# Routing to experts on one core: each expert's first block waits for the scatters that counts name, and the last group's routing stands apart from the scatters

## Chip, cores and metric

The kernel runs on one core of a Trainium2 chip. Times are device microseconds of that core; less is better. TensorE (PE), VectorE (DVE), ScalarE (ACT), GpSimd (POOL) and SyncE (SP) each run their own instruction stream in program order and meet through semaphores.

## Reference

Two layers on 32 sequences of 128 tokens with 128 channels, so 4096 tokens. Layer 0 is a gated causal attention with 8 heads and a group norm, then a mixture of 8 experts of which each token takes 2. Layer 1 is a cross attention with 16 heads and a small MLP.

```python
x = x + _L0_xattn_ref(_layernorm(x), ctx_1024, ctx_1024, ...)     # x1 in the kernel
x = x + _L0_ffn_ref(_layernorm(x), gate_w, w1, w2)                # x2
x = x + _L1_xattn_ref(_layernorm(x), ctx_1024, ctx_1024, ...)
x = x + _L1_ffn_ref(_layernorm(x), ...)

def _L0_ffn_ref(hidden_states, gate_w, w1, w2):       # 8 experts, 128 -> 512 -> 128
    gate_logits = x @ gate_w
    top_vals, top_idx = jax.lax.top_k(gate_logits, 2)
    top_w = jax.nn.softmax(top_vals, axis=1)
    combine = jnp.einsum('tke,tk->te', one_hot(top_idx, 8), top_w)
    h = jax.nn.relu(jnp.einsum('td,edf->etf', x, w1))
    expert_out = jnp.einsum('etf,efd->etd', h, w2)
    return jnp.einsum('etd,te->td', expert_out, combine)
```

## The kernel before

The work goes through three stages, each written as a loop of steps per engine, so the order of instructions on every engine is fixed by hand.

**Token stage.** Eight groups of 4 sequences (512 tokens, `NG` = 8, groups 0 to 7) run through a pipeline whose period is 8 steps. For a group g it ends with: the head norm on VectorE in four parts (`head_norm`, with `squares` and `head_rstd` on ScalarE), the affine step and the residual on POOL (`affine`, `residual0`; this gives `x1`), moments on VectorE (`moments1`), `rsqrt(1, g)` on POOL, `normalise1` on ScalarE (gives `xh2`), a transpose and the gate logits on TensorE (`tokens2`, `logits`), the choice of two experts on VectorE (`choose`), ranks by matmuls on TensorE (`rank`), and slots on VectorE (`slots`). The slot of a row is the start of its expert's region plus how many rows that expert got before, so an expert's rows fill its region in order of groups. Then POOL scatters the group's rows into the DRAM buffer `routed`: 8 indirect DMAs of 128 rows (`send(g, k)`), 64 in all, counted by the semaphores `sent`. They are spread between POOL's other steps, one a step of the loop.

**Expert stage.** 23 blocks (`NB`) of 512 rows. Blocks 0 to 7 are the first 512 rows of experts 0 to 7, at fixed places. Blocks 8 to 22 are further rows; which expert and place they have is computed on VectorE (`block_table`) and read by SP into registers. For a block SP loads w1, w2 and the rows (`load_block`); ScalarE and POOL split the weights into a rounded high part and a remainder (`weight_high`, `weight_low`); TensorE turns the rows (`tokens`), does four inner and four outer steps of three matmuls each (`up`, `down`; a step is numbered u = 4 * block + c) and turns the result back; ScalarE and VectorE evict (`inner_high`, `inner_low`), and VectorE copies the result (`expert_rows`). Before block 0's rows are loaded, SP fills the 512 rows behind each expert's last row with zeros (`fill_tails`, places read from `tails`) and waits for these fills and for all scatters:

```python
                if i == 0:
                    fill_tails()
                    sp.wait_ge(tails_filled, 16 * E0)
                    for n in range(2):
                        sp.wait_ge(sent[n].sem, sent[n].at(NG // 2 - 1))
```

Between the stages TensorE also joins w_v and w_o of layer 1 (`turn_weights(2, ..)`, `join(1, ..)`), with `joined_high` on ScalarE and `joined_low` on VectorE, and `fold_mlp` prepares the MLP's weights.

**Attention stage.** Layer 1 for each group; POOL gathers each token's two expert rows (`fetch`) and combines them. The first group's gathers run beside blocks 11 and later.

## Time and profile before

| | us |
|---|---|
| median of 3 runs (lowest, highest) | 1033.16 (1019.36, 1034.05) |
| the profiled execution: its time, its span | 1030.25, 1028.4 |
| TensorE busy | 894.4 (87%) |
| VectorE busy | 658.1 (64%) |
| ScalarE busy | 586.1 (57%) |
| POOL busy | 480.1 (47%) |
| mean granted clock of TensorE | 0.859 of full |

All durations below are from the profiled execution, which took 1030.25 us; the span from its first to its last instruction is 1028.4 us. The busy share is a mean over stages: the token stage ends at about 240 us, the expert stage runs from about 317 to 470 us, the attention stage from there to the end.

### The profile page before, as it was taken

To read this page: it belongs to the slowest core of one execution; us is meant where nothing else is said; L and a number is where in the kernel's file an instruction comes from. 1 tells how busy PE (TensorE), PEld (TensorE's weight loads), DVE (VectorE), ACT (ScalarE), POOL (GpSimd) and SP (SyncE) were. 2 spreads that over 40 slices of the span, in tenths; PEclk is the share of its full clock that TensorE was granted. 3 is DMA by queue.
4 is the path that set the end of the run, shared out by engine and by line. 5 is a ranking of instruction groups with operands and counts; after the bars stand their busy time and mean duration, and the time that the engine had idled before them with its cause. 6 is when DMAs were issued, how large, how long until landed. Compare 5 with 4: busy or idle time off the path is not lost.

```text
span 1028.4 us, 16995 instructions
## 1 busy us (share of the span) xinstructions
PE 894.4 (87%) x5322; PEld 672.6 (65%) x5322; DVE 658.1 (64%) x1631; ACT 586.1 (57%) x1868; POOL 480.1 (47%) x521
## 2 busy tenths in 40 slices
PE   4999999994136999998999999999999999999965
PEld 3445545542125888885888787787878778788752
DVE  4456777765243666665878777686777776777740
ACT  3556655542114666664566666667667666676632
POOL 4224666655433435560646536365364653643220
PEclk9666656555556999998999999999999999999985
DMA  5000110110123565541000010010000100000000
GB/s 137 12 11 23 37 42 30 42 39 24 41 105 108 164 185 171 175 136 44 29 1 19 4 29 14 2 37 6 17 25 2 34 9 6 27 2 11 1 11 11
DMA packets 50344, 46.82 MB, mean 46 GB/s; under 512 B 8128, under 2 KB 37840, under 8 KB 50256
## 3 DMA queue, kind: packets, MB, share of 16 engines
q1 hardware_dynamic: 46160, 37.34, 12.2%
q0 software_dynamic: 4096, 8.40, 2.7%
q8 instruction: 44, 0.72, 0.3%
q14 instruction: 44, 0.36, 0.1%
HBM read 31.04 MB, written 14.68 MB: 44 GB/s over the span
## 4 chain that ended last, share of the span: by engine, by line
PE 63%; issue 10%; POOL 9%; ACT 9%; DVE 8%; DMA 1%; SPq 0%; ACTq 0%; POOLq 0%; DVEq 0%
PE bank L1680 8%; PE bank L1343 8%; PE bank L1337 6%; PE bank L1339 6%; PE bank L1338 6%; PE pair L1337 4%; PE pair L1339 4%; PE pair L1338 4%; PE bank L1432 3%; POOL routed L523 3%; ACT fzone L653 3%; PE pair L1444 3%; PE bank L1455 2%; ACT fzone L877 2%; ACT rzone L870 2%
## 5 line engine op out<-in xcount | busy, mean ns | idle before, releaser
L599 POOL TENSOR_TENSOR fzone<-fzone 128x512 f32<-128x512 f32 x128 | 133.1, 1040 | 240.1 <-DVE fzone L1252 239.8
L1343 PE MATMUL bank<-ident,fzone 128*128 128x128 f32 x888 | 146.1, 291 | 79.6 <-ACT fzone L653 41.9
L877 ACT ACTIVATE fzone<-pair,fzone 128x128 f32<-128x128 f32 x512 | 180.5, 371 | 15.2 <-DVE fzone L1248 15.2
L1343 PEld LDWEIGHTS bank<-ident,fzone 128*128 128x128 f32 x888 | 111.1, 150 | 104.6 <-ACT fzone L653 44.8
L870 ACT ACTIVATE rzone<-bank 128x512 fp32r<-128x512 f32 x128 | 76.5, 597 | 142.9 <-PE bank L1339 142.9
L1680 PEld LDWEIGHTS bank<-fzone 128*128 128x128 f32 x1024 | 130.0, 191 | 18.6 <-issue 6.7
L1261 DVE TENSOR_TENSOR rzone<-bank,rzone 128x512 fp32r<-128x512 f32 x128 | 88.1, 689 | 81.8 <-ACT rzone L870 81.7
L1680 PE MATMUL bank<-fzone 128*128 128x128 f32 x1024 | 136.8, 276 | 1.0 <-DVE fzone L1257 1.0
L877 ACT ACTIVATION_READ_ACCUMULATOR fzone<-pair,fzone 128x1 f32 x512 | 108.5, 212 | 0.0
L523 POOL DMA_INDIRECT routed<-fzone,idx x64 | 64.3, 1004 | 85.7 <-issue 77.8
L1257 DVE COPY fzone<-bank 128x512 f32<-128x512 f32 x128 | 87.3, 682 | 22.0 <-PE bank L1343 21.2
L1220 DVE SCALAR_TENSOR_TENSOR rzone<-bank,rzone 128x512 fp32r<-128x512 f32 x92 | 63.5, 690 | 57.8 <-ACT rzone L845 57.7
L1337 PE MATMUL pair<-rzone 128*128 128x512 f32 x220 | 98.7, 449 | 0.2 <-DVE rzone L1261 0.2
L1248 DVE TENSOR_REDUCE fzone<-pair 128x4 f32<-128x512 f32 x128 | 87.9, 687 | 1.1 <-PE pair L1339 0.4
L1017 DVE TENSOR_TENSOR fzone<-pair,fzone 128x512 f32<-128x512 f32 x64 | 44.1, 689 | 68.3 <-ACT fzone L712 48.1
L1267 DVE COPY fzone<-bank 128x512 f32<-128x512 f32 x128 | 87.0, 680 | 0.0
L1339 PE MATMUL pair<-rzone 128*128 128x512 f32 x220 | 86.7, 394 | 0.0
L1338 PE MATMUL pair<-rzone 128*128 128x512 f32 x220 | 86.3, 392 | 0.0
L1444 PE MATMUL pair<-fzone 32*128 32x256 f32 x256 | 81.3, 625 | 3.0 <-DVE fzone L1017 3.0
L845 ACT ACTIVATE rzone<-bank 128x512 fp32r<-128x512 f32 x92 | 55.0, 598 | 41.7 <-PE bank L1339 41.2
L569 POOL DMA_INDIRECT fzone<-yout,gidx x64 | 64.0, 1000 | 29.5 <-issue 14.1
L712 ACT ACTIVATE fzone<-bank 128x512 f32<-128x512 f32 x64 | 38.0, 593 | 40.9 <-PE bank L1432 40.4
(269 smaller groups left out, 1917.8 us busy)
## 6 DMA issues: line engine op xcount, KB each, us to landing
fzone<-in_L_ffn_w_dram SPq DMA_DIRECT2D x46, 256.0 KB, 3.0
fzone<-routed SPq DMA_DIRECT2D x23, 256.0 KB, 4.0
yout<-fzone SPq DMA_DIRECT2D x23, 256.0 KB, 4.0
fzone<-in_ctx_dram SPq DMA_DIRECT2D x16, 256.0 KB, 3.0
routed<-fzone SPq DMA_DIRECT2D x9, 256.0 KB, 2.1
fzone<-in_x_dram SPq DMA_DIRECT2D x8, 256.0 KB, 3.0
out_dram<-fzone SPq DMA_DIRECT2D x8, 256.0 KB, 2.4
routed<-fzone,idx POOLq DMA_INDIRECT x64, 2.3
```

The costliest lines, as they stand in the source:

```text
L523: gp.indirect_dma_start(out=routed, out_offset=bass.IndirectOffsetOnAxis(ap=idx[:, g % 2, k:k + 1], axis=0), in_=xh2[g % 2][:, k % G, :], ...
L599: gp.tensor_tensor(pr[K % 3], pr[K % 3], pm[K % 4][:, 2, :].unsqueeze(2).to_broadcast([P, HQ, P]), ALU.mult).then_inc(p_ready.sem, 1)
L870: sc.activation(uh[n // HQ % 2][:, n % HQ, :], ring("key", n)[:, :], ACT.Copy).then_inc(uh_ready.sem, 1)
L877: last = sc.activation(pr[K % 3][:, i, :], ABANK[K % 2][:, P * i:P * i + P], ACT.Exp, bias=m[:, 0, i:i + 1], accum_out=m[:, 1, i:i + 1])
L1248: v.reduce_max(pm[K % 4][:, 0, :], heads4(ABANK[K % 2]), AX, negate=True).then_inc(a_max.sem, 1)
L1261: v.tensor_tensor(ul[n // HQ % 2][:, n % HQ, :], ring("key", n)[:, :], uh[n // HQ % 2][:, n % HQ, :], ALU.subtract).then_inc(ring_free, 1)
L1337: pe.matmul(o, lh, rh, start=start, stop=False)
L1338: pe.matmul(o, lh, rl, start=False, stop=False)
L1339: return pe.matmul(o, ll, rh, start=False, stop=stop)
L1343: last = pe.transpose(dst[:, P * b:P * b + P], src[:, b, :], ident[:])
L1444: last = pe.matmul(pair[:, i, 0:2 * P], cT[g % 2][part, b, :], qm[g % 2][part, b].rearrange("p h i -> p (h i)"), start=True, stop=True)
L1680: last = pe.matmul(HACC[:, P * b:P * b + P], pts[K % 2][:, i, :], vv[K % 5][:, i, :], start=(K % NK == 0 and i == 0), stop=(qd == 3 and i ...
```

## The change

- **Waits by counts.** After the slots of group 5, `sends_needed` on VectorE compares for each expert its rows after six groups and after five groups with 512, and writes semaphore values to `need`. The load of rows of blocks 0 to 7 waits for the scatters of groups 0 to 4, plus those of group 5 if the expert had under 512 rows after five groups, plus the last two groups' if it had under 512 after six. SP reads two values a block into registers. All other fills and scatters are waited for at block 8.
- **Zero rows.** The first 512 rows of each region are filled with zeros early in the token stage (`prefill`, eight more DMAs of 256 KB), ahead of the first scatter. The tails are filled behind max(last row, 512), two after each of the loads of blocks 1 to 4.
- **The last groups.** The loops of all engines end with t = 7, and what is left of groups 5 to 7 is written out in an order of its own, the joins of w_v and w_o in between. The affine step and residual of group 7 go from POOL to VectorE (`affine_last`). `xh2`, `idx` and `sent` are threefold. On POOL the 24 scatters of groups 5 to 7 have only two `rsqrt` between them.
- **The first eight blocks.** The weights' remainders go from POOL to VectorE, the copy of the result from VectorE to ScalarE. `block_table` is cut into nine parts, one at step c = 3 of each of the blocks 0 to 8.
- Rows and weights of a block have semaphores of their own (`r_in`, `w_in`).

```diff
@@ SP: the fills and waits
-            def fill_tails():
-                sp.wait_ge(tails_ready, 1)
-                for e in range(E0):
+            def fill_tails(i):
+                if i == 0:
+                    sp.wait_ge(tails_ready, 1)
+                for e in (2 * i, 2 * i + 1):
...
+            def first_rows_sent(i):
+                if i == 0:
+                    sp.wait_ge(need_ready, 1)
+                all_but_last, fifth = (nc.sync.value_load(need[0:1, n, i:i + 1], min_val=sent[0].at(1 - n),
+                                                          max_val=sent[0].at(2 - n)) for n in range(2))
+                sp.wait_ge(sent[0].sem, all_but_last)
+                sp.wait_ge(sent[1].sem, all_but_last)
+                sp.wait_ge(sent[2].sem, fifth)
...
                 if i == E0:
                     sp.wait_ge(table_ready, 1)
-                    sp.wait_ge(spare_filled, 16)
+                    sp.wait_ge(tails_filled, 16 * E0)
+                    for g in range(NG - 3, NG):
+                        sp.wait_ge(sent[g % 3].sem, sent[g % 3].at(g // 3))
...
-                if i == 0:
-                    fill_tails()
-                    sp.wait_ge(tails_filled, 16 * E0)
-                    for n in range(2):
-                        sp.wait_ge(sent[n].sem, sent[n].at(NG // 2 - 1))
-                sp.dma_start(xs[i % 2], rows.rearrange("o (p c) d -> p (o c) d", p=P)).then_inc(s, 16)
+                if i < E0:
+                    first_rows_sent(i)
+                sp.dma_start(xs[i % 2], rows.rearrange("o (p c) d -> p (o c) d", p=P)).then_inc(r_in[i % 2].sem, 16)
...
             for i in range(NB + 4):
                 if i < NB:
                     load_block(i)
+                if 1 <= i <= E0 // 2:
+                    fill_tails(i - 1)
@@ POOL, behind its loop
+            residual0(NG - 2)
+            send(NG - 4, SLOTS - 1)
+            rsqrt(1, NG - 2)
+            for k in range(4):
+                send(NG - 3, k)
+            rsqrt(1, NG - 1)
+            for k in range(4, SLOTS):
+                send(NG - 3, k)
+            for g in (NG - 2, NG - 1):
+                for k in range(SLOTS):
+                    send(g, k)
@@ ScalarE, behind its loop
+            head_outputs(NG - 1, G - 1)
+            top_weight(NG - 3)
+            head_rows(NG - 1, G - 1)
+            for half in range(2):
+                turned_weights(2, half)
+            normalise1(NG - 2)
+            squares(NG - 1)
+            tokens2(NG - 2)
+            head_rstd(NG - 1)
+            logits(NG - 2)
+            for i in range(4):
+                joined_high(1, i)
+            top_weight(NG - 2)
+            normalise1(NG - 1)
+            tokens2(NG - 1)
             weight_high(0)
+            weight_high2(0)
+            logits(NG - 1)
+            top_weight(NG - 1)
             tokens_high(0)
@@ VectorE
+            def affine_last(g):
...
+                la.link(v.tensor_tensor(hb, hb, row(gnw), ALU.mult))
+                la.link(v.tensor_tensor(hb, hb, row(gnb), ALU.add))
+                la.end()
+                v.tensor_tensor(x1[:, g], hb, x0[g % 4], ALU.add).then_inc(x1_ready.sem, 1)
+            def sends_needed():
+                nd.begin(0)
+                v.scalar_tensor_tensor(short[:, 0], count[(NG - 2) % 2], -float(T), region0, ALU.add, ALU.is_lt)
+                nd.link(v.scalar_tensor_tensor(short[:, 1], count[(NG - 3) % 2], -float(T), region0, ALU.add, ALU.is_lt))
+                nd.end()
+                for n in range(2):
+                    last = v.tensor_scalar(need[0:1, n, :], short[0:1, n], float(sent[0].per), float(sent[0].at(1 - n)),
+                                           ALU.mult, ALU.add)
+                last.then_inc(need_ready, 1)
...
+                if part == 0:
+                    tab.begin(0)
+                    v.tensor_scalar(first512, region0, float(T), None, ALU.add)
+                    tab.link(v.tensor_tensor(n_e, total, region0, ALU.subtract))
+                    v.tensor_tensor(tails, total, first512, ALU.max).then_inc(tails_ready, 1)
...
+            moments1(NG - 2)
+            slots(NG - 3)
+            head_norm(NG - 1, 0)
+            head_norm(NG - 1, 1)
+            choose(NG - 3, 1)
+            head_norm(NG - 1, 2)
+            sends_needed()
+            head_norm(NG - 1, 3)
+            affine_last(NG - 1)
+            moments1(NG - 1)
+            choose(NG - 2, 0)
+            joined_low(1, 0)
+            slots(NG - 2)
+            choose(NG - 2, 1)
+            for i in range(1, 4):
+                joined_low(1, i)
+            fold_mlp()
+            choose(NG - 1, 0)
+            weight_low(0)
+            slots(NG - 1)
+            weight_low2(0)
...
                 if u < FC * NB:
                     inner_low(u)
-                if c == 1 and i >= 2:
+                if u == 0:
+                    choose(NG - 1, 1)
+                    fold_last()
+                if c == 2 and i + 1 < E0:
+                    weight_low(i + 1)
+                if c == 0 and 1 <= i < E0:
+                    weight_low2(i)
+                if c == 3 and i <= E0:
+                    block_table(i)
+                if c == 1 and i >= E0 + 2:
                     expert_rows(i - 2)
@@ TensorE, behind its loop
+            outputs(SLOTS * NG - 1)
+            rank(NG - 3)
+            turn_outputs(NG - 1, G - 1)
+            for half in range(2):
+                turn_weights(2, half)
+            tokens2(NG - 2)
+            logits(NG - 2)
+            for i in range(4):
+                join(1, i)
+            rank(NG - 2)
+            tokens2(NG - 1)
+            logits(NG - 1)
...
+            rank(NG - 1)
```

SP's queue between the token stage and block 2, before. L403 and L404 load a block's two weights, L410 its rows, and each group from L382 to L383 reads one place into a register and fills one tail:

```order
L403 DMA fzone<-in_L_ffn_w_dram 128x512 [waits x1_ready]
L404 DMA fzone<-in_L_ffn_w_dram 128x4x128
L382 TENSOR_LOAD fzone [waits tails_ready]
L382 ISA x2
L383 ISA
L383 DMA routed<-fzone 128x512
...
L410 DMA fzone<-routed 128x512 [waits sent1,sent0,tails_filled]
L403 DMA fzone<-in_L_ffn_w_dram 128x512
L404 DMA fzone<-in_L_ffn_w_dram 128x4x128
L410 DMA fzone<-routed 128x512
```

The same place on SP after the change: L424 and L425 are the weights, L428 the rows, L398 the two reads of `need`, L391 and L392 a fill:

```order
L428 DMA fzone<-routed 128x512 [waits sent2,sent1,sent0]
L391 TENSOR_LOAD fzone [waits tails_ready]
L391 ISA x2
L392 ISA
L392 DMA routed<-fzone 128x512
...
L424 DMA fzone<-in_L0_ffn_w1_dram 128x512 [waits xs_turned,wl_ready,r_in0,w_in0]
L425 DMA fzone<-in_L0_ffn_w2_dram 128x4x128
L398 TENSOR_LOAD fzone
L398 ISA x2
L398 TENSOR_LOAD fzone
L398 ISA x2
L428 DMA fzone<-routed 128x512 [waits sent2,sent1,sent0]
```

The first row there is the load of block 1's rows. The wait for `tails_ready` has moved from ahead of block 0's rows to between the loads of block 1 and block 2.

POOL behind the residual of group 6, before. L523 is a scatter, L484 to L490 an `rsqrt`, L512 to L518 the affine step and residual of group 7:

```order
L518 TENSOR_TENSOR x<-fzone 128x512 [waits pool_gn]
L523 DMA routed<-fzone,idx 37376x128
L523 DMA routed<-fzone,idx 37376x128 [waits slot_ready]
L523 DMA routed<-fzone,idx 37376x128
L484 TENSOR_TENSOR rstd<-mv,small 128x4 [waits xh2_ready,ln_var1]
...
L523 DMA routed<-fzone,idx 37376x128 x5
L512 TENSOR_TENSOR fzone<-fzone 128x512 [waits hn_scaled]
L514 TENSOR_TENSOR fzone<-fzone 128x512 [waits pool_gn]
L518 TENSOR_TENSOR x<-fzone 128x512 [waits pool_gn]
L523 DMA routed<-fzone,idx 37376x128
```

And after the change, from the same residual on (L545 is a scatter, L504 the start of an `rsqrt`):

```order
L538 TENSOR_TENSOR x<-fzone 128x512 [waits gn_affine]
L545 DMA routed<-fzone,idx 37376x128
L504 TENSOR_TENSOR rstd<-mv,small 128x4 [waits xh2_ready,ln_var1]
...
L545 DMA routed<-fzone,idx 37376x128 [waits slot_ready]
L545 DMA routed<-fzone,idx 37376x128 x3
L504 TENSOR_TENSOR rstd<-mv,small 128x4 [waits xh2_ready,ln_var1]
...
L545 DMA routed<-fzone,idx 37376x128 x4
L545 DMA routed<-fzone,idx 37376x128 [waits slot_ready]
L545 DMA routed<-fzone,idx 37376x128 x7
```

The first `rsqrt` (group 6) now stands two scatters earlier, the second (group 7) behind four scatters of group 5, and group 7's affine step is gone from POOL.

VectorE at the start of block 0 after the change. L1335 is a token remainder, L1339 an inner remainder of a step, L1301 and L1307 weight remainders, L1187 to L1189 part 0 of the table:

```order
L1339 SCALAR_TENSOR_TENSOR rzone<-bank,rzone 128x512 [waits hh_ready]
L1301 TENSOR_TENSOR rzone<-fzone,rzone 128x512 [waits wh_ready]
L1339 SCALAR_TENSOR_TENSOR rzone<-bank,rzone 128x512 [waits hh_ready]
L1187 TENSOR_SCALAR fzone<-fzone 128x8
L1188 TENSOR_TENSOR fzone<-fzone 128x8
L1189 TENSOR_TENSOR fzone<-fzone 128x8 [waits dve_table]
L1339 SCALAR_TENSOR_TENSOR rzone<-bank,rzone 128x512 [waits hh_ready]
L1307 TENSOR_TENSOR rzone<-fzone,rzone 128x512 [waits wh_ready]
```

The value that SP's first fill waits for now comes behind the inner remainders of steps 2 and 3 of block 0; in before it came ahead of the joins, with no block begun.

## Rows read from the trace of the kernel before

**Rows 1.** Stretches: window, its length, busy us of each engine, clock, DMA

```profile
core 0: us, PE busy (x) PEld busy (x) DVE busy (x) ACT busy (x) POOL busy (x), PEclk, DMA share, GB/s
205.00:241.00 36.00, 31.83 (x180) 14.79 (x180) 22.26 (x85) 13.47 (x36) 20.33 (x21) 0.50 0.12 33
241.00:316.00 75.00, 15.14 (x83) 12.76 (x83) 25.45 (x131) 10.03 (x24) 31.01 (x36) 0.52 0.18 61
...
319.00:372.00 53.00, 52.62 (x248) 43.20 (x249) 30.35 (x47) 34.69 (x65) 21.48 (x17) 0.94 0.53 159
```

**Rows 2.** Waits, 241 to 317 us: total us, times, longest

```profile
PE bank L1343 <- ACT fzone L653: 26.4, 2, 17.8
...
PE bank L1343 <- DMA fzone<-routed: 20.8, 1, 20.8
```

**Rows 3.** POOL in order of time: start, duration, line, operation, idle before

```profile
239.72 1.13 POOL L518 TENSOR_TENSOR x<-fzone 128x512 f32<-128x512 f32 x1
241.00 1.02 POOL L523 DMA_INDIRECT routed<-fzone,idx  x1 [0.15 <-issue]
...
249.23 0.20 POOL L490 TENSOR_TENSOR nbias<-nbias,small 128x4 f32<-128x4 f32 x1
...
258.01 0.96 POOL L523 DMA_INDIRECT routed<-fzone,idx  x1 [1.78 <-issue]
...
292.39 0.98 POOL L523 DMA_INDIRECT routed<-fzone,idx  x1 [2.17 <-issue]
```

**Rows 4.** VectorE in order of time

```profile
253.55 0.69 DVE L1038 TENSOR_REDUCE fzone<-fzone 128x32 f32<-128x512 f32 x1 [6.08 <-ACT fzone L728]
...
256.48 0.69 DVE L1047 TENSOR_TENSOR fzone<-fzone 128x512 f32<-128x512 f32 x1
...
265.26 0.87 DVE L979 BATCH_NORM_STATS2 stats<-x 128x6 f32<-128x128 f32 x4 [4.31 <-POOL x L518]
...
325.99 0.69 DVE L1220 SCALAR_TENSOR_TENSOR rzone<-bank,rzone 128x512 fp32r<-128x512 f32 x1 [0.37 <-ACT rzone L845]
```

**Rows 5.** ScalarE in order of time

```profile
275.45 1.65 ACT L653 ACTIVATE fzone<-x,nbias,rstd 128x128 f32<-128x128 f32 x4 [17.55 <-POOL nbias L490]
...
291.02 0.60 ACT L647 ACTIVATE wvo_h<-bank 128x512 fp32r<-128x512 f32 x1 [0.37 <-PE bank L1385]
```

**Rows 6.** TensorE in order of time (L1385 a join, L1343 a turn, L1337 a matmul)

```profile
285.90 2.45 PE L1385 MATMUL pair<-fzone 64*128 64x128 f32 x13 [0.69 <-ACT fzone L643]
...
319.20 0.80 PE L1337 MATMUL bank<-rzone 128*128 128x512 f32 x1 [1.41 <-DVE rzone L1216]
...
327.91 0.60 PE L1343 MATMUL bank<-ident,fzone 128*128 128x128 f32 x4
...
347.02 0.60 PE L1343 MATMUL bank<-ident,fzone 128*128 128x128 f32 x4
...
366.47 0.65 PE L1343 MATMUL bank<-ident,fzone 128*128 128x128 f32 x4 [0.18 <-DMA fzone<-routed]
```

**Rows 7.** SP in order of time: fills; weights and rows of block 5

```profile
286.20 8.56 SPq L383 DMA_DIRECT2D routed<-fzone  x8
...
340.24 0.33 SPq L403 DMA_DIRECT2D fzone<-in_L_ffn_w_dram  x1
...
341.09 0.51 SPq L410 DMA_DIRECT2D fzone<-routed  x1
```

**Rows 8.** Stretches between the expert and attention stages, columns as in rows 1

```profile
468.00:472.00 4.00, 1.44 (x9) 0.84 (x8) 1.03 (x2) 1.56 (x4) 0.00 (x0) 0.96 0.36 131
472.00:476.00 4.00, 3.03 (x8) 2.20 (x9) 1.47 (x3) 2.36 (x6) 1.05 (x1) 0.50 0.30 86
```

**Rows 9.** The chain that ended last, in order of time: start, us, what

```profile
311.66 2.24 DMA routed<-fzone,idx
...
320.00 0.43 PE bank L1338
...
326.25 0.23 PE bank L1338
```

**Rows 10.** The page's DMA issues: count, KB each, us to landing

```profile
fzone<-routed SPq DMA_DIRECT2D x23, 256.0 KB, 4.0
```

209 lines of the change are left out of this document (115 added, 94 removed).

## Prediction

> **What bounds the kernel now.** I read the stretches first, then the waits inside the one that stands out, then the engines' rows in order of time. Three stretches matter [rows 1]. While the token stage runs (205 to 241 us) TensorE is busy 31.8 of 36 us, at the half clock. While blocks of experts run (319 to 372 us) it is busy 52.6 of 53 us. Between them lie 75 us (241 to 316) in which TensorE works 15.1. Nothing in that hole is TensorE's own: it stands there 26.4 us for the normalised tokens of the last two groups, which ScalarE in turn gets late from POOL [rows 5], and then 20.8 us for block 0's rows [rows 2].
>
> POOL's rows tell why [rows 3]. A scatter is 0.96 us busy after 1.78 us in which the engine waits for nothing that the profile shows, a pitch of 2.74. Small POOL steps stand in the same queue: the affine and residual of group 7, whose input is there at 256.48 + 0.69 = 257.2, end only at 265.2; its moments on VectorE waited 4.31 us for that and start at 265.26 [rows 4]; its rsqrt is queued behind more scatters, so ScalarE normalises it at 275.45 after 17.55 us of waiting [rows 5]. The last of the 64 scatters starts at 311.66 and lands 2.24 us later [rows 9]; SP has waited for it, and only then loads block 0's rows. The first expert matmul is at 319.20 [rows 6]. So the hole is set by POOL's scatter queue, in two ways: steps queued in it, and a wait for its end.
>
> **What the counts make of the first blocks.** Each expert's first block needs its first 512 rows. I worked the routing out from the reference's own inputs: after five groups (0 to 4) the eight experts have 594, 681, 688, 640, 580, 621, 580 and 736 rows. All are over 512, so both tests in `sends_needed` come out false for every expert, and all eight first blocks wait for the scatters of groups 0 to 4 alone. Group 4's last one starts at 241.00 us in before [rows 3]. This wait is then long over, and what sets block 0 is the routing chain of group 7, which the new order puts ahead of block 0 on TensorE, ScalarE and VectorE.
>
> **The routing chain after the change.** I start from x1 of group 6, ready at 239.72 + 1.13 = 240.9 in before [rows 3]; up to there the order is nearly the same. VectorE: moments of group 6 (1.3 us, 0.87 of it as in [rows 4]), the slots of group 5 (1.0), then the head norm of group 7. In before that norm stalls 6.08 us, because ScalarE's squares stand behind the normalisation of group 6, which waits for POOL [rows 4]. POOL's rsqrt of group 6 now comes right behind the scatter of 241.00 instead of two scatters later, so it ends at about 244.5 instead of 249.23 + 0.20 [rows 3]. ScalarE reaches that normalisation after turning w_v, at about 246.3, and the norm of group 7 ends near 252.1. The affine and residual are now three VectorE operations of 0.69 us (its 128x512 price, [rows 4]), so x1 of group 7 is ready at 254.3 instead of 265.2, and its moments at 255.6.
>
> POOL reaches the rsqrt of group 7 after four scatters of group 5 (244.9, then 3 x 2.74, end 254.1): it waits until 255.7 and ends at 257.5. Normalise 1.65 to 259.4 [rows 5], turn 1.1, copy 0.6, the two high halves of block 0's weights 1.2 (its load is issued at about 254.4), logits to 263.4. Beside this lie the joins of w_o: they took 5.7 us in before, from 285.90 on TensorE to the end of ScalarE's last copy at 291.62 [rows 5, 6], and fit between 251.8 and 257.7. VectorE: the choice of group 6 with its slots, four join remainders and the fold end at about 263.4; the choice of group 7 takes 1.9 to 265.4. The ranks of group 7 (0.3) and turning block 0's rows (1.1) follow on TensorE, VectorE does two weight remainders and slots (2.4) and the token remainder, and the first expert matmul comes at 268.6. That is 319.2 - 268.6 = **50.6 us earlier**. These steps are all priced from rows of the same operations; the sum may be off by 3 us either way, as many of them could swap which ends last.
>
> **The wait that the change adds.** SP's queue is in program order. The tails were filled ahead of block 0's rows; now the first two fills stand between the loads of block 1 and block 2, and wait for `tails_ready`. That comes from part 0 of the table, which VectorE does only after the inner remainder of step 3 (u = 3). Everything behind it on SP waits: both weights and the rows of block 2, for which TensorE and ScalarE wait. In before, the remainder of step 3 ends 7.5 us after the first expert matmul (325.99 + 0.69 - 319.20, [rows 4]); a weight remainder (0.69) and three small operations now stand in front, partly in idle time, so `tails_ready` comes at +8.5. SP's eight pairs of a register load and a fill took 8.56 us, a pitch of (8.56 - 0.33) / 7 = 1.18 us, of which 0.33 is the DMA: so 0.85 for a register load. Two fills take 2.4 us, the two weight DMAs 0.85 (340.24 to 341.09, [rows 7]), the two new register loads of `need` 1.3 to 1.7. The rows of block 2 are issued at +13.2 and land about 4.0 us later (the median of the 23 such loads, [rows 10]), at +17.2. In before TensorE turned block 2's rows at 327.91, which is +8.7 [rows 6]. So TensorE stands **8.5 us** there. Bounds: 5 (the table part earlier by 1, a landing of 2.4) and 11 (a landing stretched by the weights, fills and scatters in flight). I take 8.5, the sum from the nearest rows.
>
> After it the clock is low again. Behind the thin stretch at 468 to 472 us (1.4 us busy in 4) the granted clock is 0.50 of full, the lower of its two levels, for the next 4 us [rows 8]; block 0 began in the same way, with 0.43 us for a matmul that takes 0.23 later [rows 9], until 325. Fourteen such matmuls make **2.8 us** (0 if the clock stays).
>
> **The pitch of the first eight blocks.** In before TensorE turned block 2's rows at 327.91 and block 8's at 366.47 [rows 6], 38.56 us for six blocks or 6.43 each, nearly without waiting. Now VectorE has two weight remainders (1.4 us) in place of one copy (0.7), and a part of the table, 0.6 to 1.4. It was busy 30.4 of 53 us there and ScalarE 34.7 [rows 1], so both have over 2 us free in each block, and I take these as hidden, as well as ScalarE's new copy (0.6). What doesn't hide is on SP: the second weight remainder of block i comes about 1.0 us later than POOL did it, and the two register loads push the rows by 1.3. The slack of the row load was about 2.0 (issued 341.09, +4.0, turned at 347.02, [rows 6, 7]), so each pitch grows by some 0.4, to 6.8: **+2.3 us** over six blocks. Bounds: 0, and 1.2 a block (7 us) if the copy or the table parts don't hide.
>
> **Block 8 and the scatters.** Block 8's rows need everything. By the sum TensorE turns them at 366.47 - 37.0 = 329.5, and SP can issue block 8 from about 323. POOL's last scatters: from 257.8 there are 20 left, with nothing between them, 19 x 2.74 + 257.8 = 309.9, landed 312.1, almost as in before. Beside the eight tail fills the pitch was 0.98 + 2.17 = 3.15 once [rows 3]; with that for all it lands at 320. So the scatters hide if they keep a pitch below (323 - 2.2 - 257.8) / 19 = 3.3 us.
>
> From the rows alone: VectorE was 62% busy at 205 to 241 us [rows 1] and the scatters kept their 2.74. "SBUF — State Buffer" of the Trainium skill, section "SBUF: two separate sides", speaks against the change here: a VectorE operation with two SBUF inputs and a GpSimd operation that reads SBUF exclude each other for the whole instruction. The weight remainders that move to VectorE are of that kind. By that rule up to 1.4 us in 6.4 would be lost to POOL, a scatter pitch of 3.3, just at the point where block 8 begins to wait, so the sum would be the same 993; rival 1 is what lies beyond that point.
>
> Left out as nothing: the eight prefills (in a stage whose DMA engines are 12% busy when last seen, [rows 1]), the third buffer of `xh2` and `idx`, and `fold_last` (0.3 us in VectorE's idle time). After block 8 all is as before.
>
> **Sum.** -50.6 + 8.5 + 2.8 + 2.3 = -37.0. The profiled execution took 1030.25 us (span 1028.4): 993.2. The three timed runs have a median 2.9 us above it and one 11 below, so I keep **993 us**. What a measurement can tell from no change here is about 2%, 20 us.
>
> **Rivals.**
> 1. *Block 8 waits for the scatters* (0.22). At a pitch of 4.0 the last lands at 257.8 + 76 + 2.2 = 336; SP needs 6.4 more to have the rows at TensorE, 342.4 against 329.5: 13 us lost, 1006. For it: the DMA engines are 53% busy among the expert blocks, against 12% in the token stage, and that 3.15 beside the fills. Against it: the 2.74 held in the token stage.
> 2. *The stall at block 2 is small* (0.15), as the table part comes early or the rows land in 2.7 us and the clock stays: -50.6 + 3 + 2.3, or 985; with none of it 980.
> 3. *It doesn't do what it says* (0.04): a count differs on the chip, or one block waits for all scatters, and block 0 again starts after 312: 1030, no change.
> 4. *Slower* (0.03): the scatters starve beside the expert blocks' transfers (159 GB/s there against 33 in the token stage). Above 5.3 us a scatter block 8 comes later than in before; at 6.5 it is 257.8 + 123.5 + 2.2 + 6.4 = 389.9 against 366.5, so 1054. A 2% loss needs 6.4, over twice any row.
> 5. *The first eight blocks are bound by VectorE or ScalarE* (0.10), pitch 8.0: 7 us more, 1000.
>
> The forecast itself has 0.46. Its own spread (3 us in the chain, 5 to 11 in the stall, 0 to 7 in the pitch) and rivals 1, 2 and 5 give 979 to 1009 for 8 in 10. Faster by over 2% (below 1012.5): 0.92; within 2%: 0.05; slower: 0.03.
>
> **What the profile after would show.** First expert matmul at 266 to 272 us. SP waiting for `tails_ready` with block 2 behind it, and TensorE idle 5 to 11 us at the turn of block 2, then the half clock. Scatters ending at 310 to 318 with expert matmuls beside them. Block 8's rows issued without waiting for a scatter. From block 8 on the same distances as before. Wrong would be: an expert start at 280 or later (the chain is mis-sized), no gap at block 2, or SP standing at block 8 with a scatter as the releaser.

## The result, and the profile after

| | median us | runs | lowest to highest | ratio to before |
|---|---|---|---|---|
| before | 1032.1 | 4 | 1019.36 to 1034.05 | |
| after | 988.5 | 4 | 985.55 to 994.37 | 0.961 [0.952, 0.970] |

The changed kernel is faster by 4%; 993 was forecast. The ratios here and below leave out the runs that took over 1.5% longer than the fastest of the same kernel, so they are not always those of the medians. The profiled execution took 994.37 us (span 992.6) against 1030.25 (1028.4): 35.8 us of span less, where the sum said 37.0.

The stretches of after, with the columns of [rows 1]. The hole of 75 us has shrunk to 26 (241 to 267), and two thin places are new, one at 276 to 283 and one ahead of 332:

```profile
core 0: us, PE busy (x) PEld busy (x) DVE busy (x) ACT busy (x) POOL busy (x), PEclk, DMA share, GB/s
205.00:241.00 36.00, 28.40 (x162) 13.18 (x162) 23.52 (x86) 11.87 (x31) 21.03 (x22) 0.50 0.11 34
241.00:267.00 26.00, 15.40 (x87) 13.17 (x87) 21.35 (x110) 11.39 (x27) 11.78 (x17) 0.57 0.28 82
...
276.00:283.00 7.00, 1.02 (x5) 0.60 (x5) 1.73 (x3) 1.11 (x2) 1.92 (x2) 0.67 0.83 263
320.00:332.00 12.00, 5.69 (x25) 4.25 (x24) 5.03 (x9) 4.13 (x8) 2.15 (x2) 0.76 0.54 165
```

TensorE in order of time (L1465 a matmul of an expert, L1471 a turn): the first expert matmul, then the turned rows of blocks 2, 3, 7 and 8, the counterpart of [rows 6]:

```profile
267.33 0.80 PE L1465 MATMUL bank<-rzone 128*128 128x512 f32 x1 [1.41 <-DVE rzone L1335]
...
282.43 1.12 PE L1471 MATMUL bank<-ident,fzone 128*128 128x128 f32 x4 [5.98 <-DMA fzone<-routed]
...
290.42 0.60 PE L1471 MATMUL bank<-ident,fzone 128*128 128x128 f32 x4
...
316.95 0.60 PE L1471 MATMUL bank<-ident,fzone 128*128 128x128 f32 x4
...
330.04 1.11 PE L1471 MATMUL bank<-ident,fzone 128*128 128x128 f32 x4 [6.30 <-DMA fzone<-routed]
```

Both long waits end with a load of rows (`fzone<-routed`), and both make TensorE start again at the half clock (1.12 and 1.11 us for four turns that otherwise take 0.60). The engine's row doesn't say why the rows were late; SP's waits from 250 to 335 us do (total us, times, longest):

```profile
SPq L424 <- DVE x L1162: 38.9, 1, 38.9
SPq L391 <- DVE fzone L1189: 16.5, 1, 16.5
SPq L417 <- DVE rzone L1307: 12.5, 4, 3.8
SPq L414 <- DMA routed<-fzone,idx: 8.3, 1, 8.3
```

L391 is the wait for `tails_ready`, ahead of block 2. L414 is the wait for the last scatters, ahead of block 8: the thing that the prediction said wouldn't happen. The chain that ended last runs from the middle of the token stage through POOL's scatters, past all eight first blocks, to the load of block 8 (start us, us, what; every scatter of it is followed by an "issue" piece):

```profile
257.19 1.04 POOL routed L545
258.23 2.71 issue
260.94 0.96 POOL routed L545
261.91 1.78 issue
...
303.81 1.78 issue
305.59 0.96 POOL routed L545
306.55 3.31 issue
...
318.16 1.78 issue
319.93 2.25 DMA routed<-fzone,idx
324.75 5.24 DMA fzone<-routed
330.04 1.11 PE bank L1471 x4
```

So the last 20 scatters began at 257.19 to 319.93, a pitch (start to start) of (319.93 - 257.19) / 19 = 3.30 us, not 2.74. The last landed at 322.2, SP issued block 8's weights 1.5 us later (323.72) and its rows at 324.75, and these landed 5.24 later.

### The profile page after: what moved, and what is told of

The parts are those of the page before. It is cut to its first block, busy times and chain, and to the rows that moved or that the text cites. A ratio compares the mean times of both kernels' runs of the same rounds, so it can differ in the third digit from the quotient of the medians.

```text
span 992.6 us, 17093 instructions
## 1 busy us (share of the span) xinstructions
PE 890.6 (90%) x5322; PEld 669.1 (67%) x5322; DVE 671.4 (68%) x1647; ACT 588.9 (59%) x1876; POOL 456.9 (46%) x502
## 3 DMA queue, kind: packets, MB, share of 16 engines
q1 hardware_dynamic: 47312, 39.44, 13.2%
## 4 chain that ended last, share of the span: by engine, by line
PE 57%; POOL 13%; issue 13%; ACT 9%; DVE 8%; DMA 1%; SPq 0%; ACTq 0%; POOLq 0%; DVEq 0%
PE bank L1817 9%; PE bank L1471 8%; PE bank L1465 6%; PE bank L1467 5%; PE bank L1466 5%; POOL routed L545 4%; PE pair L1465 4%; PE pair L1467 4%; PE pair L1466 4%; ACT fzone L688 3%; ACT fzone L933 2%; PE pair L1571 2%; ACT rzone L926 2%; PE bank L1559 2%; DVE rzone L1389 2%
## 5 line engine op out<-in xcount | busy, mean ns | idle before, releaser
L1471 PE MATMUL bank<-ident,fzone 128*128 128x128 f32 x888 | 146.6, 291 | 50.9 <-ACT fzone L688 22.1
L1471 PEld LDWEIGHTS bank<-ident,fzone 128*128 128x128 f32 x888 | 111.1, 150 | 76.4 <-issue 30.0
L545 POOL DMA_INDIRECT routed<-fzone,idx x64 | 64.4, 1006 | 96.6 <-issue 93.4
L1385 DVE COPY fzone<-bank 128x512 f32<-128x512 f32 x128 | 87.4, 683 | 22.5 <-PE bank L1471 21.5
L1339 DVE SCALAR_TENSOR_TENSOR rzone<-bank,rzone 128x512 fp32r<-128x512 f32 x92 | 63.4, 691 | 56.4 <-ACT rzone L875 55.8
L1465 PE MATMUL pair<-rzone 128*128 128x512 f32 x220 | 99.1, 451 | 0.8 <-DVE rzone L1389 0.8
L1076 DVE TENSOR_TENSOR fzone<-pair,fzone 128x512 f32<-128x512 f32 x64 | 44.2, 690 | 64.2 <-ACT fzone L747 45.0
L1571 PE MATMUL pair<-fzone 32*128 32x256 f32 x256 | 77.3, 601 | 3.6 <-DVE fzone L1076 3.5
```

The lines of the kernel that those rows point to most:

```text
L545: gp.indirect_dma_start(out=routed, out_offset=bass.IndirectOffsetOnAxis(ap=idx[:, g % 3, k:k + 1], axis=0), in_=xh2[g % 3][:, k % G, :], ...
L1465: pe.matmul(o, lh, rh, start=start, stop=False)
L1471: last = pe.transpose(dst[:, P * b:P * b + P], src[:, b, :], ident[:])
L1571: last = pe.matmul(pair[:, i, 0:2 * P], cT[g % 2][part, b, :], qm[g % 2][part, b].rearrange("p h i -> p (h i)"), start=True, stop=True)
```

## The experiments

The first expert matmul of kernels with one and the same token stage comes at 256.9 to 269.9 us (scatter ring of 256 bytes), so the traces are compared by distances: first expert matmul to the turned rows of block 8 (the third column, in us), and from there to the end of the span. The second distance is 660.8 to 665.2 us in all profiles, before and after.

| kernel | first matmul | to block 8 | median us (runs) |
|---|---|---|---|
| before | 319.20 | 47.3 | 1032.1 (4) |
| after / again | 267.33 / 268.87 | 62.7 / 62.8 | 988.5 (4) / 998.4 (4) |
| fills two blocks later | 269.92 | 61.2 | 998.8 (4) |
| all scatters awaited | 325.95 | 56.8 | 1042.9 (2) |
| ring 512 / again | 260.90 / 262.50 | 57.4 / 58.1 | 976.5 (6) / 982.5 (6) |
| ring 512 and late fills / again | 257.37 / 262.17 | 50.0 / 49.7 | 971.1 (4) / 969.6 (6) |
| ring 1024 | 262.30 | 58.2 | 982.6 (2) |
| before with ring 512 | 291.86 | 46.8 | 1002.9 (4) |
| one column / light weights / light rows | 256.91 / 267.36 / 267.87 | 62.8 / 59.7 / 60.7 | 985.6 / 992.9 / 992.8 (1 each) |

**Which of the two waits counts.** The tail fills are moved two blocks back, so that SP doesn't stand before block 2:

```diff
-                if 1 <= i <= E0 // 2:
-                    fill_tails(i - 1)
+                if 3 <= i < 3 + E0 // 2:
+                    fill_tails(i - 3)
```

> The changed kernel with SP's four pairs of tail fills moved from behind the loads of blocks 1 to 4 to behind the loads of blocks 3 to 6, so that no wait for tails_ready stands ahead of block 2's load; everything is computed. Theory A (block 8's wait for the last scatters covers the stall at block 2): TensorE's 6 us wait at block 2 goes, blocks 3 to 7 come 6 to 8 us earlier, SP then waits for the scatters about 15 us instead of 8.3, block 8's rows are turned at 330 us as before, and the time is within 2 us of the changed kernel (ratio to the kernel before 0.955 to 0.965). Rival B (the stall at block 2 is on the path by itself): block 8 is turned at about 322 us and the time falls by 6 to 8 us, ratio about 0.953.

No stall is left at block 2 (turned 8.7 us after the first matmul, as in before), and yet the distance to block 8 fell by 1.5 us only. The median, 998.8 (984.96 to 1005.48), is no better than that of the changed kernel; it lies 10 us above it, where theory A had 2, and no ratio is given. The turn of block 8, at 331.12, was as theory A had it. SP's wait for the scatters and TensorE's at block 8 have taken over what was saved. SP, then TensorE:

```profile
SPq L414 <- DMA routed<-fzone,idx: 14.3, 1, 14.3
```

```profile
331.12 1.11 PE L1471 MATMUL bank<-ident,fzone 128*128 128x128 f32 x4 [12.33 <-DMA fzone<-routed]
```

8.3 us of waiting have become 14.3. In the changed kernel the end of the first eight blocks is set by POOL's scatters.

**The new routing order without the counts.** All rows of blocks 0 to 7 wait for every scatter:

```diff
-                sp.wait_ge(sent[0].sem, all_but_last)
-                sp.wait_ge(sent[1].sem, all_but_last)
-                sp.wait_ge(sent[2].sem, fifth)
+                for g in range(NG - 3, NG):
+                    sp.wait_ge(sent[g % 3].sem, sent[g % 3].at(g // 3))
```

> The changed kernel with one part undone: the rows of blocks 0 to 7 wait for the scatters of all groups instead of those the counts name; everything is computed. Theory A (the new order of the last group's routing alone brings nothing, since the scatter queue has the same length): the scatters, with no expert block beside them, keep 2.74 us and end near 311 us, block 0 is turned at about 316 us, the time is 1022 to 1032 us, no change against the kernel before. Rival B (taking steps out of POOL's queue shortens it by itself): scatters end at 300 us or earlier, time about 1018.

1042.9 us, ratio 1.011 [1.006, 1.015]: 1% above before, less than the 2% taken for a change, and neither number was met. Without the counts the whole is no faster, since SP stands 56.6 us for the scatters, and the stall at block 2 (5.74 us), with the clock and the pitch behind it, is no longer covered by a wait for scatters and costs in full: 56.8 us to block 8 against 47.3. The last scatter, too, began later than in before, at 318.40 against 311.66 [rows 9]. This part says nothing on the new order of the routing: the first of the last 24 scatters was already 9.5 us later (253.28 against 243.81), and from it to the last one took 65.1 us against 67.9. With SP silent, the scatters kept their pitch of 2.74 to the end (idle before each 1.78 or 1.79):

```profile
315.65 0.96 POOL L544 DMA_INDIRECT routed<-fzone,idx  x1 [1.78 <-issue]
318.40 0.96 POOL L544 DMA_INDIRECT routed<-fzone,idx  x1 [1.79 <-issue]
```

```diff
-    nc = _bacc.Bacc("TRN2", target_bir_lowering=False, num_devices=1, dynamic_dma_scratch_size=256)
+    nc = _bacc.Bacc("TRN2", target_bir_lowering=False, num_devices=1, dynamic_dma_scratch_size=512)
```

 Rival B (the 1.78 us between scatters is POOL's own work on the indices): the pitch stays 2.74 in the token stage and 3.3 beside the expert blocks and the time stays at 988.

976.5 us, ratio 0.937 [0.934, 0.941]: theory A, with a lower time than its 980 to 984. POOL in order of time:

```profile
269.45 0.95 POOL L545 DMA_INDIRECT routed<-fzone,idx  x1 [1.82 <-issue]
270.71 0.96 POOL L545 DMA_INDIRECT routed<-fzone,idx  x1 [0.30 <-issue]
271.97 0.97 POOL L545 DMA_INDIRECT routed<-fzone,idx  x1 [0.30 <-issue]
...
287.32 0.95 POOL L545 DMA_INDIRECT routed<-fzone,idx  x1 [0.30 <-issue]
```

Two of three scatters now follow after 0.30 us of idle time in place of 1.78, a pitch of 1.26. The last one starts at 287.32, not at 319.93; SP has no wait for scatters, and block 8 is turned 7.5 us after block 7 in place of 13.1:

```profile
276.16 1.11 PE L1471 MATMUL bank<-ident,fzone 128*128 128x128 f32 x4 [5.89 <-DMA fzone<-routed]
...
310.85 0.60 PE L1471 MATMUL bank<-ident,fzone 128*128 128x128 f32 x4
...
318.34 0.66 PE L1471 MATMUL bank<-ident,fzone 128*128 128x128 f32 x4 [0.69 <-DMA fzone<-routed]
```

So the 1.78 us of "issue" in [rows 3] were no work of POOL's but room in the ring: at 256 bytes a scatter stands until the one ahead has landed. The traces say so scatter by scatter. In the eight profiles with 256 bytes there are 319 scatters that stand right behind another on POOL, and each begins 0.50 us after the landing of the one ahead, at pitches from 2.73 to 5.89 us. It also shows where SP would be without the wait: it issued block 8's weights at 312.60, 1.75 us behind block 7's turn at 310.85.

The ring twice as large again:

> The changed kernel with the ring at 1024 bytes in place of 256. Theory A (the ring's room sets the pitch up to the issue's own 1.0 us and 0.3 behind it): nearly every scatter follows in about 1.3 us, without the 1.8 us of each third one at 512 bytes; since no block waits for scatters at 512 bytes already, the time is within 1% of 976.5 us. Theory B (a larger ring costs SBUF traffic or holds the queues): the time is more than 1% above 976.5 us.

982.6 us (two runs; 0.954 [0.942, 0.967], unclear at 2%), 0.6% above 976.5 and with the same distance to block 8: the scatters were already out of the way. Of the last 20 scatters all but three follow within 0.31 us, and theory A holds.

And the ring alone in the kernel before:

> The kernel before, with the descriptor ring of the indirect transfers at 512 bytes in place of 256 and nothing else changed. Theory A (the pitch of the scatters, 2.74 us, is the ring's room: one waits until the one ahead has landed): the last group's scatters, which the first expert block waits for in this kernel, follow each other in about 1.3 us, and the first expert matmul comes at least 15 us before its 319.2 us; nothing behind it waits for scatters, so the time falls by as much, to about 1005 to 1017 us. Theory B (the ring matters only where scatters run beside expert blocks): the start does not move by more than 5 us, and the time stays within 1% of 1032 us. If A holds, the gain of ring and counts together (976.5 us) is the sum of two parts that overlap, since both take out the same wait for the last scatters.

1002.9 us (986.21 to 1003.54) beside 1030.9 for before on that chip; no ratio is given. That is theory A, just below its 1005 to 1017. The first expert matmul came 27.3 us earlier, where it had at least 15. The two causes overlap: at block 8's turn (366.47, 338.63, 330.04, 318.34 us) the ring alone is worth 27.8, the counts alone 36.4, both 48.1 and not 64.2, since both remove the wait for the last scatters. Each of these numbers has some us of the token stage's own spread in it, but a part of that is the ring's. From POOL's residual of group 5 to that of group 6 it is 26.9 to 27.7 us in the eight profiles with 256 bytes (212.34 to 239.43 in the changed kernel), and 24.5 to 24.8 in the six with more (208.89 to 233.44 with 512 bytes). So the scatters held up POOL's other steps in the token stage too, and the ring is worth more than the distance to block 8 shows.

**Why the pitch grew from 2.74 to 3.30.** The first candidate is VectorE. The remainders of the weights have moved to it; blocks 2 to 7 now compute one column of each (the rest is left out of the computation):

```diff
-                v.tensor_tensor(w1l[i % 2], ws1[i % 2], w1h[i % 2], ALU.subtract).then_inc(wl_ready.sem, 1)
+                n = T if i < 2 else 1
+                v.tensor_tensor(w1l[i % 2][:, 0:n], ws1[i % 2][:, 0:n], w1h[i % 2][:, 0:n], ALU.subtract).then_inc(wl_ready.sem, 1)
...
-                v.tensor_tensor(w2l[i % 2], ws2[i % 2], w2h[i % 2], ALU.subtract).then_inc(wl_ready.sem, 1)
+                n = P if i < 2 else 1
+                v.tensor_tensor(w2l[i % 2][:, :, 0:n], ws2[i % 2][:, :, 0:n], w2h[i % 2][:, :, 0:n], ALU.subtract).then_inc(wl_ready.sem, 1)
```

> The changed kernel, but for blocks 2 to 7 VectorE's two weight remainders write one column instead of all (the low parts of these weights are left out). Theory A (the scatters are slowed by the DMA traffic of the expert blocks): their pitch from 267 to 322 us stays at 3.2 to 3.4 us, block 8 is turned at about 330. Rival B (VectorE's operations with two inputs in SBUF shut POOL out): the pitch falls towards 2.75, the last scatter starts at about 311 instead of 320, and block 8 is turned at about 323.

The last 14 scatters, 264.30 to 309.65, had a mean pitch of 45.35 / 13 = 3.49 us, against 45.19 / 13 = 3.48 for the last 14 of the changed kernel (274.74 to 319.93), and SP waited 9.5 us for them. The weight remainders on VectorE are not it. Block 8 was turned at 319.67 and not at theory A's 330 only because the first expert matmul came 10.4 us earlier; the distance is 62.8 us, as before the edit.

The run shows one thing more. The turns of blocks 4 and 5 in it:

```profile
286.48 0.60 PE L1473 MATMUL bank<-ident,fzone 128*128 128x128 f32 x4
...
292.86 0.60 PE L1473 MATMUL bank<-ident,fzone 128*128 128x128 f32 x4
```

From turn to turn it is 6.37 us for the blocks 3 to 7, as in before (334.28 to 359.77 in four blocks), where the changed kernel has 6.63 (290.42 to 316.95). So the remainders on VectorE cost TensorE 0.26 us a block.

The second candidate is SP's traffic, tried in two halves:

```diff
-                sp.dma_start(ws1[i % 2], w1_e.rearrange("o p f -> (o p) f")).then_inc(w_in[i % 2].sem, 16)
-                sp.dma_start(ws2[i % 2], w2_e.rearrange("o (c p) d -> p (o c) d", p=P)).then_inc(w_in[i % 2].sem, 16)
+                few = 2 <= i < E0
+                n = 16 if few else T
+                sp.dma_start(ws1[i % 2][:, 0:n], w1_e.rearrange("o p f -> (o p) f")[:, 0:n]).then_inc(w_in[i % 2].sem, 16)
+                n = 1 if few else FC
+                sp.dma_start(ws2[i % 2][:, 0:n], w2_e.rearrange("o (c p) d -> p (o c) d", p=P)[:, 0:n]).then_inc(w_in[i % 2].sem, 16)
```

> The changed kernel, in which expert blocks 2 to 7 load only 16 of the 512 columns of their first weights and one of the four chunks of the second; the rest of those weights is left out of the computation. Everything else stays. Theory A (the scatters beside expert blocks take 3.3 us each in place of 2.74 because their writes and descriptors share the DMA engines with 1.5 MB a block of weights): the pitch of the last 19 scatters falls to 2.7 to 2.9 us, the last lands near 314, and the wait for them ahead of block 8's load is under 3 us in place of 8.3. Theory B (it is GpSimd's own issuing that is slower beside the blocks, by work of the other engines on SBUF): the pitch stays at 3.1 to 3.6 us and the wait at 6 us or more.

```diff
-                sp.dma_start(xs[i % 2], rows.rearrange("o (p c) d -> p (o c) d", p=P)).then_inc(r_in[i % 2].sem, 16)
+                n = 1 if 2 <= i < E0 else G
+                sp.dma_start(xs[i % 2][:, 0:n], rows.rearrange("o (p c) d -> p (o c) d", p=P)[:, 0:n]).then_inc(r_in[i % 2].sem, 16)
```

> The changed kernel, in which expert blocks 2 to 7 load one of the four chunks of their rows (64 KB of 256); the other rows of those blocks are left out, the weights are whole. Theory A (the row loads delay the scatters: in the changed kernel the scatters that follow more than 3 us after the one ahead are those issued within some 3 us of a row load, and they were so too with light weights, where the pitch was still 3.2 us): from the row load of block 2 on, the pitch of the scatters falls below 3.0 us from 3.4, no scatter waits over 3 us longer than the regular 1.8 us of idle time, and block 8's load waits under 4 us for the last. Theory B (weights, stores of finished blocks, or writes of other engines delay them): the pitch from block 2's row load on stays at 3.2 us or more, with the long intervals where they were.

(A block's weights are two loads of 256 KB, so 0.5 MB, and not the 1.5 MB that the first expectation names.) In both the pitch was that of theory B, and in neither did theory A's number come. With light weights the last 19 intervals have a mean of 60.48 / 19 = 3.18 us and the last 11 of 3.34; with light rows the last 11 have 36.66 / 11 = 3.33, against 3.45 for the same 11 in the changed kernel. SP's wait fell from 8.3 to 5.7 and to 6.8 us: less of a fall than theory A asked for, and with the light weights just below theory B's 6. Neither kind of transfer does it by itself. But nor does the work of the engines, as theory B of the light weights had it. The kernel with the late fills has both cases side by side. Its stretches, columns as in [rows 1], the first with SP's transfers in flight, the second while SP stands for the last scatters and block 7 is at work until 319:

```profile
302.00:313.00 11.00, 10.96 (x55) 8.30 (x54) 8.33 (x19) 8.46 (x16) 2.88 (x3) 1.00 0.67 216
314.00:322.00 8.00, 4.78 (x23) 3.35 (x21) 4.63 (x7) 2.80 (x5) 2.65 (x4) 0.96 0.08 25
```

Its scatters in the same time (POOL), and a weight remainder on VectorE, with two SBUF inputs, that runs beside the one of 318.72:

```profile
305.58 0.96 POOL L545 DMA_INDIRECT routed<-fzone,idx  x1 [2.19 <-issue]
309.26 0.96 POOL L545 DMA_INDIRECT routed<-fzone,idx  x1 [2.72 <-issue]
313.22 0.96 POOL L545 DMA_INDIRECT routed<-fzone,idx  x1 [3.00 <-issue]
315.97 0.96 POOL L545 DMA_INDIRECT routed<-fzone,idx  x1 [1.78 <-issue]
318.72 0.96 POOL L545 DMA_INDIRECT routed<-fzone,idx  x1 [1.79 <-issue]
321.45 0.96 POOL L545 DMA_INDIRECT routed<-fzone,idx  x1 [1.78 <-issue]
```

```profile
318.69 0.75 DVE L1307 TENSOR_TENSOR rzone<-fzone,rzone 128x512 fp32r<-128x512 f32 x1
```

With the DMA engines 67% busy and VectorE 76%, a scatter comes after 3.15 to 3.96 us; with them at 8%, and VectorE still 58% busy, after 2.73 to 2.75. The same shows in the changed kernel: from 263.69 to 274.74, while SP issues nothing and, from 267.33 on, the first two blocks run, the four intervals are 2.75 to 2.80; from 276 on, when SP's transfers are back, the median time from issue to landing is 2.8 us in place of 2.3:

```profile
routed<-fzone,idx POOLq DMA_INDIRECT x7, 2.3
```

```profile
routed<-fzone,idx POOLq DMA_INDIRECT x13, 2.8
```

Together with the ring this gives the mechanism: with room for one scatter, the pitch is its landing and 0.5 us more, and whatever lengthens the landing lengthens the pitch. That SP's transfers lengthen it is read from the stretches with and without them; no run takes all of them away beside running blocks. Which property of SP's transfers does it (bytes, packets or their bunching), the runs don't tell: on SP's queue 7.9 MB in 276 to 320 us gave 3.45 us for the last 11 intervals, 6.7 MB 3.33, 5.2 MB 3.34.

**Both waits taken out.** The late fills and the ring of 512 bytes together:

> The changed kernel with both edits that were tried apart: the tail fills issued two blocks later and the ring at 512 bytes. The first takes out the stall of 6 us at block 2, the second the wait of block 8 for the scatters; alone the first was worth nothing, since block 8's wait covered it. Theory A (with the cover gone both show): block 8's turned rows stand about 50.5 us behind the first expert matmul (seven regular blocks of 6.6 us and the first of 8.7 less the clock's ramp), against 57.4 with the ring alone and 62.7 in the changed kernel, and the median comes 5 to 8 us under that of the ring alone, at 968 to 972 us. Theory B (something else than rows and scatters sets block 8's turn, such as its weights): the turn stays at 55 to 58 us behind the first matmul, and the median within 3 us of 976.5.

> The ring at 512 bytes once more, beside the kernel that also has the late fills, since their medians (976.5 and 971.1 us) came from different chips and their intervals overlap. Theory A (the distance from first expert matmul to block 8's turned rows, 57.4 us here and 50.0 us with the late fills, is worth its size at the end): a median of 973 to 978 us. Theory B (what the fills save comes back later): within 3 us of the other.

> Late fills and the ring at 512 bytes once more. Theory A: 5 to 8 us under the ring alone on the same chip, 966 to 972 us, with block 8's turned rows again some 50 us behind the first expert matmul. Theory B: within 3 us of the ring alone.

The distance to block 8 is 50.0 and 49.7 us, against 57.4 and 58.1 with the ring alone, as theory A had it. From the first expert matmul to the end of the span it is 712.4 and 713.1 us against 718.8 and 718.8, so some 6 us of the 7 to 8 are left at the end. The medians are 971.1 (ratio 0.938 [0.926, 0.951]) and 969.6 (0.946 [0.939, 0.953]); the ring alone had 976.5 on another chip and, on the chip of the second comparison, 982.5 (0.953 [0.943, 0.963]), above the 973 to 978 expected. The intervals of the ratios overlap, so the times don't settle the 6 us; the traces, twice the same, are what shows them. It has the lowest medians here, 5 to 6% under before. The turns of blocks 7 and 8 in the second profile, where TensorE waits 0.45 us for block 8's rows:

```profile
304.61 0.60 PE L1471 MATMUL bank<-ident,fzone 128*128 128x128 f32 x4
...
311.85 0.66 PE L1471 MATMUL bank<-ident,fzone 128*128 128x128 f32 x4 [0.45 <-DMA fzone<-routed]
```

The same edit that was worth 1.5 us up to block 8 in the changed kernel is worth 7 to 8 there now, and 6 at the end: what covered it is gone.

**The changed kernel once more**, on that chip:

> The changed kernel once more, unchanged, on the same chip as the two best versions. Both theories: a median of 986 to 992 us; the profile shows a gap of about 6 us ahead of block 2's turned rows and one of 5 to 8 us ahead of block 8's.

998.4 us (983.21 to 1001.64), above the 986 to 992 expected, beside 1021.6 for before there. No ratio is given. The trace is the same as the first: gaps of 5.78 us at block 2 and 5.71 at block 8, and 62.8 us to block 8. The medians differ by 10 us for one and the same code, and those of before by as much the other way, so a difference of medians from two chips says little here, and the distances say more.

## Why the prediction held, and which step of it failed

The total came out 1.2 us from the sum, since several misses cancelled, and that is in part luck. By the parts of the sum, in the profiled executions:

| term | forecast | measured | from |
|---|---|---|---|
| first expert matmul | -50.6 | -51.9 | 319.20 to 267.33 |
| stall at block 2 | +8.5 | +6.4 | turned at +15.1 against +8.7 |
| half clock after it | +2.8 | +1.4 | blocks 2 to 3: 7.99 against 6.63 |
| pitch of the blocks | +2.3 | +1.2 | 6.63 against 6.43, six blocks |
| wait at block 8 | 0 | +6.5 | blocks 7 to 8: 13.09 against 6.63 |
| after block 8 | 0 | +0.6 | 662.6 against 661.9 |
| sum | -37.0 | -35.8 | |

**Right: the chain of routing.** x1 of group 7 was ready at 252.15 + 0.69 = 252.8 (254.3 forecast, 265.2 in before), on VectorE as said. From POOL's residual of group 6 to the first expert matmul it took 239.43 to 267.33, or 27.9 us, where the sum had 268.6 - 239.7 = 28.9. This distance repeats: 27.4 to 27.9 us in all six profiles of the changed kernel and its variants whose ring is 256 bytes and whose blocks go by the counts. The start itself doesn't (256.9 to 269.9), so that the term of -50.6 was met within 1.3 us is partly luck. That all eight first blocks need the scatters of five groups only was right as well: SP waited for no scatter ahead of block 8, though 20 were still to begin when block 0's rows were issued at 255.20.

```profile
252.15 0.69 DVE L1162 TENSOR_TENSOR x<-fzone 128x512 f32<-128x512 f32 x1
```

**Right in kind, too large: the stall at block 2.** The mechanism was as described: SP stood 16.5 us at L391. VectorE wrote the tails 7.7 us after the first matmul (8.5 forecast), SP issued block 2's rows at 279.56, or +12.2 (+13.2), and they were at TensorE 2.9 us later, where I had put the page's median of 4.0 [rows 10]. It wasn't an empty stretch: the DMA engines were 83% busy at 276 to 283 us. But the new reads of `need` put the rows 1.6 to 2.0 us behind the second load of weights, where before had 0.5 (340.61 to 341.09), and the rows of blocks 2 to 7 landed 2.8 to 3.4 us after their issue, against 3.4 to 4.0 in before. The prediction counted these reads as a delay only. That the space is what shortens the landing, no run tries by itself. The clock came back sooner than in 14 matmuls.

```profile
274.84 0.17 DVE L1189 TENSOR_TENSOR fzone<-fzone 128x8 int32<-128x8 f32 x1
```

**Half the size, and from another place: the pitch of the blocks.** The prediction took VectorE's weight remainders as hidden and gave the growth to the row loads. TensorE waited for no row load in blocks 3 to 7, and with the remainders nearly gone the pitch was 6.37 us as in before; so the 0.26 us a block are VectorE's. (The 6.43 of the table takes in block 8, turned 6.70 us behind block 7.)

**Wrong: "the scatters hide".** The prediction set 3.3 us as the pitch up to which they would, and kept 2.74. Measured were 3.30, and the limit itself had moved. It had been taken from SP being free at about 323, when block 7 would be turned (329.5 less a pitch of 6.8); the first four terms came out 5.9 us smaller together, and block 7 was turned at 316.95. SP would have issued block 8's weights 1.75 us later (the ring's trace), at 318.7, and from the last landing to that issue it takes 1.5, so the limit was (318.7 - 1.5 - 2.2 - 257.2) / 19 = 3.04 us. At 3.30 it was passed: issued at 323.72, 5.0 us late, and with a landing of the rows of 5.24 us, against 4.67 in the ring's trace, 5.6 at the turn (13.1 against 7.5 us). The other 0.9 us of the 6.5 in the table belong to block 8's own load, and stand in the ring's trace too. This was rival 1, at a mean pitch far below the 4.0 with which it was priced.

The evidence for a higher pitch was there: 3.15 us beside fills and DMA engines 53% busy [rows 1, 3]. A plainer one lies in the same trace of before and was not read. SP issued block 0's two loads of weights at 265.20 and 265.59, with no expert block begun, and the scatter beside them was followed only 4.10 us later:

```profile
265.33 1.01 POOL L523 DMA_INDIRECT routed<-fzone,idx  x1 [0.15 <-issue]
269.43 0.96 POOL L523 DMA_INDIRECT routed<-fzone,idx  x1 [3.09 <-issue]
```

I had put the 2.74 of the token stage against it. The step asked what VectorE would do to the scatters, and of the transfers only in rival 1.

By "SBUF — State Buffer" of the Trainium skill, section "SBUF: two separate sides", a VectorE operation with two SBUF inputs and a GpSimd operation that reads SBUF shut each other out, and the prediction's estimate from it was a pitch of 3.3. No such loss shows here, though the number came: over the last 14 scatters the pitch was 3.49 with the weight remainders nearly gone and 3.48 with them, and 2.73 beside one of them, which took 0.75 us in place of 0.69. "DMA: Bandwidth & Descriptors" of the Trainium skill, section "Queues, rings and completion order", has each DMA engine go round between the queues for which it has work, a whole packet from each in turn. The trace fits that, without showing the packets' turns: beside SP's transfers a scatter lands after 2.8 us (median), without them after 2.3.

**Why the misses cancelled.** It wasn't chance alone. Once block 8 waits for the scatters, its turn is the last landing plus 7.9 us (322.2 to 330.04; 7.1 to 7.8 in the other five profiles with that wait), whatever the first eight blocks do: the late fills took out a stall of 6 us, and the time stayed. The smaller terms made TensorE reach that wait earlier, and it waited longer. Had the scatters kept 2.74 us, these terms would have shown in full. That the scatters ended just where the sum had block 8 (330.04 against 329.5) is luck: the pitch came out at 3.30, the very value up to which the prediction said that the sum stays.

## What to carry to other kernels

Where a load is freed from a wait, its old releaser is still running and will be met by the next load that needs it; work out the pitch of that releaser beside the traffic that now lies over it, and take the limit with the smallest values of the other terms as well, not with their middle. Idle time marked "issue" between equal indirect transfers is worth a test with more descriptor room: at block 8's turn one number gave here three quarters of what the counts gave (27.8 us against 36.4), and both are better than either. And an edit that gives nothing may only be covered: try it again once the cover is gone.

## What the runs showed of the hardware

- Indirect transfers of POOL, 128 rows of 512 bytes each: at a ring of 256 bytes each begins 0.50 us after the landing of the one ahead (319 of 319 pairs in eight profiles), so a pitch of 2.74 us while SP's queue is silent, and up to 4.28 beside its transfers (305.59 to 309.87 in the changed kernel); at 512 bytes 1.26 us for two of three, at 1024 for 17 of 20.
- A load of 256 KB of rows landed in 2.8 us at block 2 of the changed kernel, 1.7 us behind the second of two loads of weights, and in 5.24 at block 8, 0.6 us behind them and right ahead of two loads of the next stage's data.
